# Criss-cross attention on one core: two full-size matmuls with an unread result ahead of each block's column energies

**Profiler page.** One profiled execution on the slowest core, in us unless ns is written; L12 is line 12 of the kernel. 1 busy time (PEld: TensorE's weight loads), 2 busy tenths in 40 slices (PEclk: granted clock), 3 DMA queues, 4 the chain that ended last, 5 costly groups with the idle time before them and its releaser, 6 DMA issues.

```text
span 4497.2 us, 103217 instructions
## 1 busy us (share of the span) xinstructions
PE 3921.9 (87%) x33838; PEld 2558.1 (57%) x33838; DVE 2569.5 (57%) x4190; ACT 1888.6 (42%) x4339; POOL 1335.9 (30%) x1358
## 2 busy tenths in 40 slices
PE   7997999979998799987999789987999979998766
PEld 3555555655555555565555555555555555556565
DVE  4555665655656566565665656556556555666433
ACT  3544444444443444444444444444444444443321
POOL 0004222332224322242222422225222342224424
PEclk9995999869997799968999589995999869997555
DMA  4541888628985488945999279881888728895589
GB/s 122 145 132 49 271 272 277 209 87 270 281 272 176 121 274 271 289 124 176 285 283 279 72 233 286 268 263 42 274 269 278 221 79 276 269 278 169 155 257 285
DMA packets 1064986, 971.36 MB, mean 216 GB/s; under 512 B 68048, under 2 KB 990160, under 8 KB 1064400
## 3 DMA queue, kind: packets, MB, share of 16 engines
q1 hardware_dynamic: 963024, 813.17, 59.1%
q10 hardware_dynamic: 101376, 151.01, 11.0%
HBM read 633.61 MB, written 330.30 MB: 214 GB/s over the span
## 4 chain that ended last, share of the span: by engine, by line
PE 44%; DMA 22%; DVE 10%; POOL 7%; issue 6%; SPq 6%; ACT 3%; POOLq 0%; DVEq 0%; ACTq 0%
PE bank L822 20%; PE bank L856 11%; DMA res<-in_x 9%; PE bank L885 7%; DMA v_slot<-v_dram 6%; DVE x_amax L601 5%; DMA row_st<-row_exp_dram 4%; POOL kept L397 3%; DMA out<-kept 3%; PE bank L881 2%; POOL res L408 2%; POOL kept L419 2%; ACT row_st L473 2%; PE bank L833 2%; SPq L295 2%
## 5 line engine op out<-in xcount | busy, mean ns | idle before, releaser
L419 POOL TENSOR_TENSOR kept<-res,kept 128x384 f32<-128x384 f32 x768 | 857.1, 1120 | 2364.9 <-DMA res<-in_x 2180.5
L626 DVE SCALAR_TENSOR_TENSOR v_st<-bank,v_st 128x512 f16<-128x512 f32 x576 | 398.0, 691 | 1079.6 <-ACT v_st L480 1074.5
L822 PE MATMUL bank<-wv_hi,xh 128*128 128x512 f16 x2304 | 886.2, 385 | 0.0
L822 PE MATMUL bank<-wv_lo,xh 128*128 128x512 f16 x2304 | 882.6, 383 | 0.0
L822 PE MATMUL bank<-wv_hi,xl 128*128 128x512 f16 x2304 | 881.2, 382 | 0.0
L480 ACT ACTIVATE v_st<-bank 128x512 f16<-128x512 f32 x576 | 345.1, 599 | 819.5 <-PE bank L822 818.9
L856 PE MATMUL bank<-roww_hi,v_slot 96*128 96x96 f16 x6144 | 531.1, 215 | 76.5 <-DMA v_slot<-v_dram 63.7
L856 PE MATMUL bank<-colw_hi,v_slot 96*128 96x96 f16 x6144 | 490.3, 216 | 112.2 <-ACT kept L489 62.4
L489 ACT ACTIVATE kept<-bank,gbv,u_col 128x384 f32<-128x384 f32 x384 | 373.7, 1004 | 420.7 <-DMA out<-kept 220.1
L643 DVE SCALAR_TENSOR_TENSOR kept<-bank,u_row,kept 128x384 f32<-128x384 f32 x768 | 452.2, 612 | 134.8 <-PE bank L856 115.1
L856 PEld LDWEIGHTS bank<-colw_hi,v_slot 96*128 96x128 f16 x6144 | 442.7, 104 | 141.6 <-ACT kept L489 69.4
(11 more groups left out here) (115 smaller groups left out, 5779.6 us busy)
## 6 DMA issues: line engine op xcount, KB each, us to landing
v_slot<-v_dram SPq DMA_DIRECT2D x1536, 192.0 KB, 4.3
x_ring<-in_x ACTq DMA_DIRECT2D x192, 768.0 KB, 7.3
v_dram<-v_st SPq DMA_DIRECT2D x576, 256.0 KB, 5.1
res<-in_x SPq DMA_DIRECT2D x768, 192.0 KB, 5.0
out<-kept SPq DMA_DIRECT2D x768, 192.0 KB, 4.9
row_exp_dram<-row_st SPq DMA_DIRECT2D x192, 144.0 KB, 4.7
row_st<-row_exp_dram SPq DMA_DIRECT2D x192, 144.0 KB, 2.2
x_ring<-in_wvT SPq DMA_DIRECT2D x1, 1024.0 KB, 5.6
```

What stands on the lines that cost most here:

```text
L419: pool.tensor_tensor(kept[:, j * BL:(j + 1) * BL], res[:, j % RR, :], kept[:, j * BL:(j + 1) * BL], ALU.add).then_inc(s_out, 1)
L626: dve.scalar_tensor_tensor(out=v_st[:, j, :, 1, :], in0=v_ps[(b * GR + j) % 2].rearrange("p (g c) -> p g c", g=CH), scalar=1.0 / P_SCALE, ...
L822: last = pe.matmul(v_ps[(b * GR + j) % 2], v[:, b % 2, c, j * P:(j + 1) * P], w[:, c, :], start=c == 0 and i == 0, stop=c == CH - 1 and i ...
```

**Timings so far.**

| | before |
|---|---|
| time, median of 3 | 4491.33 us (4490.31 to 4500.2) |
| profiled execution | 4499.01 us, span 4497.2 us |
| mean granted TensorE clock | 0.857 of full |
| TensorE matmul busy | 3921.9 us (87%) |
| VectorE busy | 2569.5 us (57%) |
| ScalarE busy | 1888.6 us (42%) |
| GpSimd busy | 1335.9 us (30%) |
| mask and energies in the chain that ended last (L881, L885) | 2% and 7% |

**Reference program.**

```python
q = einsum('nchw,oc->nohw', x, wq) + bq      # 64 channels
k = einsum('nchw,oc->nohw', x, wk) + bk      # 64 channels
v = einsum('nchw,oc->nohw', x, wv) + bv      # 512 channels
e_row = einsum('ncyx,ncyi->niyx', q, k)
e_col = einsum('ncyx,ncix->niyx', q, k)
e_col = where(diag, -1e30, e_col)            # a pixel is not counted twice
attn = softmax(concatenate([e_row, e_col], axis=1), axis=1)
a_row, a_col = attn[:, :96], attn[:, 96:]
out = einsum('niyx,ncyi->ncyx', a_row, v) + einsum('niyx,ncix->ncyx', a_col, v)
return gamma * out + x
```

**Patch.** Ahead of each block's column energies, and ahead of the wait for its column copy, TensorE multiplies a 128 by 128 piece of the value weights with 512 columns of them, twice, into a bank that nothing reads at that time. One wait is added at the start of `weights`: for VectorE to have read the last values from the banks.

```diff
+            def warm(n):
+
+                for i in range(n):
+                    pe.matmul(v_ps[0], wv_hi[:, 0, 0:P], wv_hi[:, i % CH, :], start=True, stop=True)
+
             def weights(k, more):
+                pe.wait_ge(s_vlo, k * (NB * GR) + NB * GR)
                 pe.wait_ge(s_rexp, k * NB + NB)
                 pe.wait_ge(s_out, k * (CH * NB) + SEED)
                 for i in range(NB):
                     if i >= 4:
                         pe.wait_ge(s_cexp, k * NB + (i - 3))
+                    warm(2)
                     pe.wait_ge(s_kcol, k * NB + (i + 1))
                     pe.matmul(e_ps[i % 4], ident_bf[:, :], neg_diag[:, :, :].rearrange("p l n -> p (l n)"),
                               start=True, stop=False)
```

**Predicted.** TensorE, hanging on its clock, was taken to bound the column energies: 0.30 us less for each of 192 blocks, minus 58 us, with 28 us given back, net 30 to 35 us less: 4458 us, range 4415 to 4658.

**Effect.** New time over old: 1.0326, so slower.

| | before | after |
|---|---|---|
| time, median of 4 | 4490.82 us (4486.21 to 4500.2) | 4640.55 us (4635.58 to 4647.81) |
| span of the profiled execution | 4497.2 us | 4633.8 us |
| mean granted clock | 0.857 | 0.845 |
| TensorE matmul busy | 3921.9 us | 4074.2 us |
| VectorE busy | 2569.5 us | 2562.6 us |

The ratio is 1.0326, with a 95% interval of 1.031 to 1.0341. The granted clock is the share of TensorE's full clock that it was given; every change of it in the traces of these runs is one between 0.50 and 1.00, and values between are means over a change. The timeline of TensorE and of the engines around it in steady column energies shows what became of the pace of the earlier trace rows. The columns are start us, us, engine, line, operation, count, and in brackets the idle time before it with its releaser. L877 is the two added matmuls, L888 the mask, L892 the energies.

The account below looks back on a forecast made before the run.

Parts of the forecast that it names:

- What bounds the stage: Column energies: TensorE alone sets the pace, 2.00 us a block, 192 blocks, about 385 us; each microsecond counts for the kernel.
- The step that failed: Column energies: full-array matmuls, about three tenths of each block's time at half clock, likelier than not lift TensorE's clock.
- a start of three blocks at half clock: First three or so blocks of each image take 2.86 us instead of 1.7, giving 28 us back.
- The gain if the clock rises: Column energies: a block takes about 1.7 us, 0.30 us less for each of 192 blocks, minus 58 us.
- the surcharge for the other engines: Column energies: VectorE and the handover of the column copies bring a block from 1.6 to about 1.7 us.
- The way to the other side: Column energies: clock stays at half, two matmuls cost 0.86 us a block, plus 165 us, about 4655 us; slower: chance 0.37.

Follow-up runs that it names:

- the kernel with the strong start: Against the changed kernel, eight matmuls instead of two ahead of each image's first three blocks, two ahead of the other 21: 4430.92 us against 4499.33 us of before.

**Why the prediction was wrong.**

The prediction was 4458 us, about 33 us faster, with chances of 0.56 for faster and 0.37 for slower. The kernel came out at 4640.55 us, 149.7 us slower. The main cause: two matmuls of 128 rows and 512 columns ahead of each of 192 blocks never lifted TensorE's clock from 0.50, so they were bare extra work on the engine that sets the pace, about 0.81 us from each mask to the next (18.57 us over the 23 such steps of an image), or 148.6 us in all. With the matmuls taken out and the added wait kept, the kernel was back at 4496.09 us, ratio 1.0001 (0.998 to 1.0022) to the kernel before.

- **What bounds the stage: right.** TensorE was said to have no slack in the column energies, and the time there to pass to the end undiminished. In the changed kernel it is busy 40 us of 40, and 148.6 us more in the stage became 149.7 us more between the medians (136.6 us between the two profiled executions).
- **The step that failed: that two matmuls over the full 128 by 128 array, three tenths of a block's time, would likelier than not lift the clock.** It rested on two sights: the clock is full where such matmuls run one after the other in the projection (1.00 from 808 to 814 us in the trace of before, the stretch around), and it had a mean of 0.90 over 2 us among the transposes of the same image. Neither says what two of them do between energies that fill 64 of 128 rows. On the chip two left the clock at 0.50 in all eight images, four lifted it in three of eight, in the middle of the stage, and eight lifted it in all, by the third block. No row shows a start of three blocks at half clock, which the prediction charged to each image with 28 us in all: it was the author's estimate. In the changed kernel it became all 24, and with eight matmuls ahead of each block the clock was at 1.00 by the third at the latest.
- **What held it down.** Not the f32 type alone: with each f32 product replaced by four f16 products of the same 64 rows and 96 columns the clock stayed at 0.50 (2.73 us a block, 4627.97 us). With the same f16 products over 128 rows, and no other change to the kernel, it rose within the first three blocks of every image (1.44 us a block, 4401.11 us). So between such f16 products it was their 64 rows that kept two full-size matmuls from being enough. Two things are not shown: that the rows decide for the real f32 energies as well, of which no version with 128 rows was run, and that the chip had no part, as the version with 128 rows ran once, on another chip than the one with 64. The kernel before had nearly the same mean clock on both (0.856, and 0.853 to 0.858).
- **Missing altogether: what raises the clock and what keeps it are two questions.** The prediction treated the clock as one thing that rises or doesn't. With eight matmuls ahead of the first three blocks of each image and two ahead of the rest, the clock was full for the rest of the stage, 1.55 us a block, and the kernel took 4430.92 us against 4499.33 us of before on the same chip. The same two matmuls a block that could not raise the clock did run with it up for 21 blocks (in one run; whether the changed kernel ran on the same chip is not known). The changed kernel did not come to this state: the engine pauses between projection and column energies (0.58 us busy of 2 in the first image), the clock is at 0.50 by the second block of every image, and it does not come back in the stage. That the pause brings it down is read from this order of events and was not tested, and it can't be all: in the first image of the kernel with the strong start TensorE was busy 0.42 us of 2 in the pause, and the clock stayed full, with eight matmuls a block behind it.
- **The gain if the clock rises: right kind, too small a size.** It was 0.43 us for the two, 0.24 for the mask and 0.92 for the energies, rounded up to 1.7 us a block for VectorE and the copies. One matmul's 0.22 us is the distance of two starts in the earlier trace rows (811.25 minus 811.03) at a clock of 1.00; its 0.43 at half clock was an estimate from that and the 0.50 of the earlier trace rows, and the changed kernel's two took 0.83 us at 0.50 (893.00 minus 892.17), 0.42 each. Measured with the clock up, in the kernel with the strong start: 1.55 us, which is 0.44 for the two, 0.26 for the mask and 0.85 from the start of the energies to the start of the next block (their records span 0.92 us, but the next matmul starts before the last one ends). TensorE is busy 30 of 30 us there; VectorE, at 27.51, does not set the pace yet. The terms that were too large were the surcharge for the other engines, 0.1 us a block, and the energies, by 0.07 us.
- **The way to the other side: right.** The rival, "the clock stays at half", was priced at 0.86 us a block, plus 165 us, 4655 us. It measured 0.81 us and 4640.55 us; of four matmuls the second pair did cost 0.86 us (3.67 instead of 2.81 us a block). It deserved the larger chance: in the steady window of the kernel before TensorE was busy 20 us of 20 at 0.50, so a busy engine alone did not lift the clock, and no row showed that two full-size matmuls a block would.

The profile's busy time does not tell the clock: TensorE was busy 40 us of 40 at 0.50 in the changed kernel (1450 to 1490 us), and 30 of 30 at 1.00 in the one with eight matmuls in the first three blocks of an image (862 to 892 us).

Open: whether the energies alone, with no extra matmuls, would keep a clock that has been raised, and whether fewer than eight matmuls in each of the first three blocks would be enough. Neither was tried. So it is shown that the clock stays up with two matmuls a block, and not that it needs them.

**What to carry to other kernels.**

Work added to lift TensorE's clock is paid at half clock in every round until the clock has risen (0.81 us a block here), so first read the granted clock of the stage with the extra work in, not the engine's busy share. Ask for raising and keeping apart: a few rounds with much full-size work at the start of a stage (eight matmuls for three blocks here), then little, gave 68 us back in one run, where two in every round cost 150 us and eight in every round 148 us. Where short matmuls share the stage, look at the rows that they fill as well as at their time: here 64 or 128 rows went with 0.50 or 1.00 of the clock.

**What the runs showed of the hardware that was not expected.**

- The same instruction stream ran at either clock, depending on what had gone before: two 512-column matmuls, mask and energies took 2.81 us a block at 0.50 in all images of the changed kernel and 1.55 us at 1.00 in all images of the kernel with eight in the first three blocks, from the fourth block on.
- Four matmuls a block left the clock at half in five images and saw it rise in the 14th, 21st and 8th block in three; once up it did not fall again before the last mask. With that amount an image took between 57.6 and 84.4 us from first to last mask for the same work, within one execution.
- A pause does not always cost the clock: in the first image of the kernel with eight matmuls ahead of the first three blocks, TensorE was busy 0.42 us of 2 ahead of the stage, and the clock stayed at 1.00 through the pause and through all 24 blocks. In the changed kernel it was busy 0.58 us of 2 there, and the clock was at 0.50 by the second block.
- With f16 products in place of the energies and two 512-column matmuls a block, the clock was 0.50 with 64 filled rows (busy 40 us of 40) and 0.99 with 128 (busy 20 of 20), in one run of each, on two chips.
